# Layer 0 of a window-attention and global-attention kernel laid out as two sides of 64 partitions

### Which function is being tuned?

```python
# layer 0, per image
xw = x.reshape(bn, c, nh, WS, nw, WS).transpose(0, 2, 4, 3, 5, 1).reshape(bn * nh * nw, N, c)
qkv = xw @ qkv_w.T + qkv_b
qn = q / jnp.clip(jnp.linalg.norm(q, axis=-1, keepdims=True), 1e-12)
kn = k / jnp.clip(jnp.linalg.norm(k, axis=-1, keepdims=True), 1e-12)
attn = jax.nn.softmax(jnp.einsum('bhnd,bhmd->bhnm', qn, kn) * scale + bias[None], axis=-1)
out = jnp.einsum('bhnm,bhmd->bhnd', attn, v) ... @ proj_w.T + proj_b
h = jax.nn.relu(_group_norm(x + out, gn1_w, gn1_b, GROUPS))
m = _group_norm(h, mlp_gn_w, mlp_gn_b, GROUPS)
m = jax.nn.relu(jnp.einsum('bchw,ec->behw', m, mlp_w1) + mlp_b1[None, :, None, None])
m = jnp.einsum('behw,ce->bchw', m, mlp_w2) + mlp_b2[None, :, None, None]
z = jax.nn.relu(_group_norm(h + m, gn2_w, gn2_b, GROUPS))
# layer 1, per image: n = 3136 tokens, 4 heads of 16 channels
qkv = jnp.einsum('oc,bchw->bohw', w_qkv, z)
attn = jax.nn.softmax(jnp.einsum('bhdn,bhdm->bhnm', q, k) * scale, axis=-1)
out = jnp.einsum('bhnm,bhdm->bhdn', attn, v).reshape(b, c, h, w)
return jnp.einsum('oc,bchw->bohw', w_proj, out) + z
```

### What does the change do?

The tokens of layer 0 are laid out as two sides: groups 0 to 3 on partitions 0-63, groups 4 to 7 on partitions 64-127. The weights of qk, wval, mlp1, gqk and gv are held twice, once on each side. Products with 64 input channels come in pairs, one on the upper and one on the lower 64 rows of the array, into two PSUM banks; products with 64 output channels (wproj, mlp2) come in pairs on the two column halves, into one bank. `final` uses one 128 x 128 block-diagonal weight. Residuals, statistics, activations and copies of layer 0 work on 128 partitions and half as many columns. The middle tile of z, which lies across the two sides, is copied to `z_mid`. Both halves of an image are now finished together, at the start of the next image, in two blocks of 784 columns by 128 partitions; the store of stage 0 waits until their sums are loaded. The scheduler's durations and its list of steps with a divided array are changed to suit.

```diff
-    "qk": (("PE", 140), ...), "wval": (("PE", 155), ("DVE", 61)), "mlp1": (("PE", 140), ("ACT", 118)),
-    "mlp2": (("PE", 140), ...), "gqk": (("PE", 140), ...), "gv": (("PE", 100), ("DVE", 51)), "scale": (("POOL", 370),),
+    "qk": (("PE", 75), ...), "wval": (("PE", 160), ("DVE", 114)), "mlp1": (("PE", 75), ("ACT", 87)),
+    "mlp2": (("PE", 142), ...), "gqk": (("PE", 75), ...), "gv": (("PE", 65), ("DVE", 70)), "scale": (("POOL", 185),),
...
-SWITCH, TILED, URGENT = 9, ("weigh", "sum", "wscore", "wpv"), 7
+SWITCH, TILED, URGENT = 9, ("weigh", "sum", "wscore", "wpv", "wproj", "qk", "wval", "mlp1", "mlp2", "gqk"), 7
...
-    needs = {**attention_needs(), **finish_needs(1), **finish_needs(0, at("store", 6), at("write", 1))}
+    needs = {**attention_needs(), **finish_needs()}
...
+    needs[at("store", 0)] += [(at("sums", 0), None), (at("sums", 1), None)]
...
+        def group_of(n):
+            return n % 2 * SIDE + n // 2
+        def side(s):
+            return slice(CH * s, CH * s + CH)
+        def span(i):
+            return slice(i * GTOK, (i + 1) * GTOK)
...
                 elif it.kind == "qk":
-                    for j in range(2):
-                        g = 2 * it.i + j
-                        last = mm(PS[:, it.bank + j, 0:GTOK], w_qk0[:], x_w[:, g * GTOK:(g + 1) * GTOK],
+                    for s in range(2):
+                        last = mm(PS[:, it.bank + s, 0:GTOK], w_qk0[side(s), :], x_w[side(s), span(it.i)],
                                   start=True, stop=True)
...
                 elif it.kind == "wval":
                     for w in range(8):
-                        last = mm(PS[0:2 * WTOK, it.bank, w * CH:(w + 1) * CH],
-                                  x_tw[:, w, :, :].rearrange("c a m -> c (a m)"), w_v0[:], start=True, stop=True)
+                        for s in range(2):
+                            last = mm(PS[0:2 * WTOK, it.bank + s, w * CH:(w + 1) * CH],
+                                      x_tw[side(s), w, :, :].rearrange("c a m -> c (a m)"), w_v0[side(s), :],
+                                      start=True, stop=True)
...
                 elif it.kind == "wproj":
-                    mm(PS[0:CH, it.bank, 0:GTOK], w_p0[:], tok_qk[:, g * GTOK:(g + 1) * GTOK], start=True, stop=True)\
-                        .then_inc(s_win_proj, 1)
+                    for s in range(2):
+                        last = mm(PS[side(s), it.bank, 0:GTOK], w_p0[:], tok_qk[:, span(s * SIDE + i)],
+                                  start=True, stop=True)
...
                 elif it.kind == "mlp1":
-                    for e in range(2):
-                        last = mm(PS[:, it.bank + e, 0:GTOK], w_1[:, 128 * e:128 * e + 128],
-                                  tok_qk[0:CH, c * GTOK:(c + 1) * GTOK], start=True, stop=True)
+                    for s in range(2):
+                        last = mm(PS[:, it.bank + s, 0:GTOK], w_1[side(s), 128 * e:128 * e + 128],
+                                  tok_qk[side(s), span(i)], start=True, stop=True)
...
                 elif it.kind == "mlp2":
                     for e in range(2):
-                        last = mm(PS[0:CH, it.bank, 0:GTOK], w_2[:, e, :], hidden[:, 2 * (c % 2) + e, :],
-                                  start=(e == 0), stop=(e == 1))
+                        for s in range(2):
+                            last = mm(PS[side(s), it.bank, 0:GTOK], w_2[:, e, :], hidden[i % 2][:, e, s, :],
+                                      start=(e == 0), stop=(e == 1))
...
                 elif it.kind == "gv":
-                        last = mm(PS[:, it.bank + n_ // 8, (n_ % 8) * CH:(n_ % 8 + 1) * CH],
-                                  z_w[:, tile * 128:(tile + 1) * 128], w_v1[:], start=True, stop=True)
+                    for n in range(4 * it.i, 4 * it.i + 4):
+                        for s in range(2):
+                            z0 = (n + s * (SPLIT + 1)) * 128 - s * HALF
+                            last = mm(PS[:, it.bank + s, n % 4 * CH:(n % 4 + 1) * CH], z_w[side(s), z0:z0 + 128],
+                                      w_v1[side(s), :], start=True, stop=True)
+                    if it.i == 2:
+                        last = mm(PS[:, it.bank, 4 * CH:5 * CH], z_mid[:], w_v1[:], start=True, stop=True)
...
                 elif it.kind == "final":
-                        sl = slice((2 * k + j) * GTOK, (2 * k + j + 1) * GTOK)
-                        last = mm(PS[0:CH, it.bank + j, 0:GTOK], w_p1[:], att[:, sl], start=True, stop=True)
+                        last = mm(PS[:, it.bank + j, 0:GTOK], w_p1[:], att[:, k, span(j)], start=True, stop=True)
```

More of the change, by code:

```diff
@@ L91, in step @@
         needs[this] = [b if isinstance(b, tuple) and not isinstance(b, Step) else (b, None) for b in before]
[L93 to L97, removed]
+    for i in range(SIDE):
+        step(at("xload", i), *([at("xorder", i - 2)] if i >= 2 else []))
+        step(at("xorder", i), at("xload", i))
+        step(at("qk", i), at("xorder", i), *([at("stack", 3)] if attended else []))
@@ L98, in layer0_needs @@
         step(at("spread", i), at("norms"))
-    step(at("sum"), *all_of("qk", 4))
+    step(at("sum"), *all_of("qk", SIDE))
     step(at("norms"), at("sum"))
[L101 to L105, removed]
-        for half in range(2):
[L107 to L113, removed]
+    for n in range(GROUPS):
+        i, later = n // 2, n > 0
+        step(at("kload", n), (at("spread", i), 1), *([(at("wscore", n - 1, 1), 0)] if later else []))
+        step(at("queries", n), at("kload", n))
+        if n % 2 == 0:
+            step(at("twice", i), at("xorder", SIDE - 1), *([(at("wval", i - 1), 0)] if later else []))
+            step(at("wval", i), at("twice", i), *([(at("wpv", n - 1), 0)] if later else []))
+        else:
+            step(at("wproj", i), at("wpv", n), (at("spread", SIDE - 1), 1))
+        for half in range(2):
+            step(at("wscore", n, half), at("queries", n), *([(at("wtrans", n - 1, half), 0)] if later else []))
+            step(at("wexp", n, half), at("wscore", n, half))
+            step(at("wsum", n, half), at("wexp", n, half))
+            step(at("wtrans", n, half), at("wsum", n, half), *([(at("wpv", n - 1), 0)] if later else []))
+        step(at("wpv", n), at("wval", i), at("wtrans", n, 0), at("wtrans", n, 1))
@@ L119, in group_norm @@
         step(at("affine", i), at("gn", i, 1))
-    group_norm(0, *all_of("wproj", GROUPS))
-    for c in range(4):
+    group_norm(0, *all_of("wproj", SIDE))
+    for c in range(2):
         step(at("relu", c), at("affine", 0))
@@ L126, in layer0_needs @@
         step(at("zrelu", c), at("affine", 2))
[L127 to L135, removed]
+    group_norm(1, *all_of("hstats", 2))
@@ new lines, in layer0_needs @@
+    for i in range(SIDE):
+        for e in range(2):
+            step(at("mlp1", i, e), at("mlp_in", i // 2), *([(at("mlp2", i - 2), 0)] if i >= 2 else []))
+        step(at("mlp2", i), at("mlp1", i, 0), at("mlp1", i, 1))
+        step(at("gqk", i), *all_of("zrelu", 2))
+        step(at("piece_m", i), at("gqk", i))
+        step(at("piece_l", i), at("piece_m", i))
+    group_norm(2, *all_of("mlp2", SIDE))
+    step(at("zstore"), *all_of("zrelu", 2))
+    step(at("zmid"), *all_of("zrelu", 2))
@@ L136, in layer0_needs, with finish_needs @@
     for k in range(3):
-        step(at("gv", k), *all_of("zrelu", 4))
+        step(at("gv", k), at("zmid"))
     for h in range(3):
         left = [at("weigh", (2 * h + 2) * TILES - 1)] if attended else []
-        step(at("stack", h), *all_of("piece_l", 4), *left)
+        step(at("stack", h), *all_of("piece_l", SIDE), *left)
         step(at("vcopy", h), *all_of("gv", 3), *left)
     return needs
[L145 to L152, removed]
+def finish_needs():
+    needs = {}
+    for k in range(2):
+        needs[at("sums", k)] = []
+        needs[at("zload", k)] = [(at("final", k - 1), None)] if k else []
+        needs[at("srecip", k)] = [(at("sums", k), None)]
+        needs[at("rden", k)] = [(at("srecip", k), None)]
+        needs[at("rspread", k)] = [(at("rden", k), None)] + ([(at("write", k - 1), None)] if k else [])
+        needs[at("scale", k)] = [(at("rspread", k), None)]
+        needs[at("final", k)] = [(at("scale", k), None), (at("zload", k), None)]
+        needs[at("write", k)] = [(at("final", k), None)]
+    return needs
@@ L194, in earliest_unit @@
     first, period = 18, 13
-    for g in range(GROUPS):
-        base = first + period * g
+    for n in range(GROUPS):
+        base = first + period * n
         for half in range(2):
-            quad[at("wscore", g, half)], quad[at("wtrans", g, half)] = base + 1.5 * half, base + 5 + 1.5 * half
-        quad[at("wval", g)], quad[at("wpv", g)], quad[at("wproj", g)] = base + 3, base + 8.5, base + 10
+            quad[at("wscore", n, half)], quad[at("wtrans", n, half)] = base + 1.5 * half, base + 5 + 1.5 * half
+        quad[at("wval", n // 2)] = quad.get(at("wval", n // 2), base + 3)
```

(64 more changed lines are left out.)

448 lines of the change are left out of this document (221 added, 227 removed).

### Where does the old version spend its time?

One profiled execution on the slowest core, in us unless ns is written; L12 is line 12 of the kernel. 1 busy time (PEld: TensorE's weight loads), 2 busy tenths in 40 slices (PEclk: granted clock), 3 DMA queues, 4 the chain that ended last, 5 costly groups with the idle time before them and its releaser, 6 DMA issues.

```text
span 10119.9 us, 221389 instructions
## 1 busy us (share of the span) xinstructions
PE 9685.7 (96%) x69254; PEld 3807.6 (38%) x69254; DVE 7762.6 (77%) x10052; ACT 6507.8 (64%) x14066; POOL 974.3 (10%) x834
## 2 busy tenths in 40 slices
PE   5899999999999999999999999999999999999998
PEld 2333333333333343333433333333333433333332
DVE  4787777878778787787877778777787877878785
ACT  1466666666666667666666666666666666666676
POOL 3100101010010110101101010010101101011000
PEclk8799999999999999999999999999999999999999
DMA  0202011020110201102011020201102011020100
GB/s 24 35 7 39 10 21 27 6 41 8 22 26 5 42 8 27 21 8 40 7 29 20 9 39 7 37 13 21 27 6 41 9 24 24 5 43 8 25 16 16
DMA packets 109028, 213.92 MB, mean 21 GB/s; under 512 B 52854, under 2 KB 84534, under 8 KB 107706
## 3 DMA queue, kind: packets, MB, share of 16 engines
q1 hardware_dynamic: 107842, 198.78, 12.2%
HBM read 66.03 MB, written 41.47 MB: 11 GB/s over the span
## 4 chain that ended last, share of the span: by engine, by line
PE 83%; DVE 5%; DMA 4%; SPq 3%; issue 2%; ACT 2%; POOL 1%; DVEq 0%; ACTq 0%; POOLq 0%
PE PS L1304 23%; PE PS L1293 21%; PE PS L1159 20%; PE PS L1200 3%; DVE small L945 3%; PE PS L1218 2%; DMA x_in<-in_x 2%; PE PS L1208 2%; PE PS L1248 2%; PE PS L1256 2%; SPq L677 2%; ACT exps L881 1%; PE PS L1282 1%; PE PS L1273 1%; PE PS L1236 1%
## 5 line engine op out<-in xcount | busy, mean ns | idle before, releaser
L881 ACT ACTIVATE exps<-PS 128x392 f32<-128x392 f32 x12800 | 5591.0, 499 | 3029.7 <-PE PS L1293 2919.7
L945 DVE TENSOR_REDUCE small<-PS 128x1 f32<-128x784 f32 x6400 | 5942.3, 967 | 1172.7 <-PE PS L1159 1126.8
L1293 PE MATMUL PS<-q_stack,k_stack 99*128 99x392 bf16 x12800 | 3524.3, 336 | 31.8 <-ACT exps L881 19.3
L1159 PE MATMUL PS<-k_stack,q_stack 96*128 96x392 bf16 x12800 | 3186.0, 338 | 150.8 <-DVE small L945 79.6
L1304 PE MATMUL PS<-exps,v_all 128*32 128x392 f32 x25600 | 2823.2, 513 | 19.4 <-ACT exps L881 13.2
L1293 PEld LDWEIGHTS PS<-q_stack,k_stack 99*128 99x128 bf16 x12800 | 1200.0, 98 | 2418.8 <-ACT exps L881 1566.3
L1159 PEld LDWEIGHTS PS<-k_stack,q_stack 96*128 96x128 bf16 x12800 | 1049.3, 99 | 1728.4 <-DVE small L945 894.1
L1304 PEld LDWEIGHTS PS<-exps,v_all 128*32 128x32 f32 x25600 | 507.5, 108 | 998.5 <-issue 603.0
L780 POOL TENSOR_TENSOR win_scores<-win_scores,small 128x784 f32<-128x784 f32 x256 | 383.8, 1500 | 3351.2 <-DVE small L995 3351.2
L1200 PE MATMUL PS<-kmask,tok_unit 113*64 113x392 f32 (+1 forms) x2048 | 391.5, 506 | 7.5 <-DMA tok_unit<-in_query_ident 7.5
L983 DVE TENSOR_REDUCE small<-PS 128x16 f32<-128x784 f32 x256 | 249.2, 973 | 129.3 <-PE PS L1200 124.8
(11 more groups left out here) (102 smaller groups left out, 3938.5 us busy)
## 6 DMA issues: line engine op xcount, KB each, us to landing
q_stack<-tok_qk SPq DMA_DIRECT2D x320, 98.0 KB, 3.5
k_stack<-tok_qk SPq DMA_DIRECT2D x320, 98.0 KB, 4.2
kmask<-tok_unit SPq DMA_DIRECT2D x1024, 12.2 KB
scratch_att<-o_st SPq DMA_DIRECT2D x512, 26.0 KB
att<-scratch_att SPq DMA_DIRECT2D x33, 392.0 KB
z_half<-scratch_z SPq DMA_DIRECT2D x33, 392.0 KB, 11.1
inv_sums<-scratch_rden SPq DMA_DIRECT2D x132, 98.0 KB, 3.3
out<-inv_sums SPq DMA_DIRECT2D x33, 392.0 KB, 3.7
```

The costliest lines, as they stand in the source:

```text
L881: nc.scalar.activation(exps(u), PS[:, u % SCORE_BANKS, 0:GTOK], ACT.Exp, scale=D1 ** -0.5).then_inc(s_exps, 1)
L945: nc.vector.tensor_reduce(max_parts[:, n_:n_ + 1], slot(), op=ALU.max, axis=AX.XY)\
L1159: last = mm(PS[:, it.bank + j, 0:GTOK], q_stack[0:STACK, stage // 2, tile * 128:(tile + 1) * 128], k_stack[0:STACK, stage // 2, chunk * GT ...
L1293: mm(PS[:, u % SCORE_BANKS, 0:GTOK], k_stack[0:STACK + SHIFT, h, kt * 128:(kt + 1) * 128], q_stack[0:STACK + SHIFT, h, c * GTOK:(c + 1) * ...
```

### What were the times without the change?

| what | value |
|---|---|
| median of the timed runs | 10134.87 us |
| profiled execution, and its span | 10121.69 us, 10119.9 us |
| granted TensorE clock, mean | 0.968 |
| TensorE busy | 9685.7 us (96%) |
| VectorE busy | 7762.6 us (77%) |
| ScalarE busy | 6507.8 us (64%) |
| GpSimd busy | 974.3 us (10%) |
| VectorE reductions of the maxima (L945) | 5942.3 us, 967 ns each |
| TensorE, products of qk (L1173) and of gqk (L1264) | 123.6 us and 102.0 us |
| TensorE, products of wval (L1208) and wproj (L1236) | 210.6 us and 112.7 us |
| TensorE, products of mlp1 (L1248) and mlp2 (L1256) | 199.5 us and 192.5 us |
| TensorE, products of gv (L1273) and final (L1282) | 111.0 us and 117.8 us |
| TensorE waiting, largest: max for the reduction of L945 | 79.6 us |
| TensorE waiting, next: qk for the ordered x of L758 | 61.2 us |

### What was predicted before the run?

The prediction took TensorE to bound the kernel, busy for 9685.7 of 10119.9 us. It summed 10135 - 464 (saved products) + 30 (waits) + 12 (last image's finishes) to about 9710 us, range 9630 to 9830.

### What happened to the run time?

The edit saved 4.0% of the run time.

The kernel after takes 9743.36 us (median of four runs, 9740.52 to 9747.04); the one before took 10145.84 us (median of four, 10125.32 to 10175.44). The ratio is 0.9601, 95% interval 0.9575 to 0.9628: about 4% faster. The prediction of 9710 us, range 9630 to 9830, holds the time; its account of where the time goes holds only in part.

A forecast was written before the change was run, and what follows sets the result against it.

The forecast's parts named there:

- The main step: TensorE bounds the kernel; most TensorE time that layer 0 frees, about 464 us over 16 images, comes off the end.
- the weak step: Pairs on row halves (K = 64, all columns) overlap on TensorE, priced at 0.80 us a pair; no row showed it.
- The rival of 9970 us: Row-half pairs do not overlap; only wproj, mlp2 and final gain, some 11 us per image; no chance of its own.
- The rival of a drain at each change of layout: Some 28 new steps pay up to 0.8 us per image at array layout changes, about 10200 us; slower: 0.03.
- The sum of saved TensorE time: Layer 0 and finish products in eight groups save about 29 us per image, 464 us over 16.
- Mlp2: Layer 0's mlp2 products, as pairs at 0.80 us, go from 11.1 to 6.4 us per image.
- What is given back: Time added back to the forecast: 30 us for waits with the two-slot ring, about 12 us after the last store.
- The width of VectorE's and ScalarE's operations: Residuals, statistics and activations use 128 partitions instead of 64, so these engines should not become the limit; no time given.
- the two slots: The two-slot ring will leave some more waits, for which 30 us are given back.

### Why was the prediction right in its time and not in all its steps?

- **The main step held: TensorE's time for the products of layer 0 and of the finish is what the change saves.** With weights padded so that no pair overlaps and the last projection made once for each side, but layout and wide operations kept, the kernel took 10113.3 us, and 10134.1 us with an order made for it, against 9743.4 for the changed kernel and 10121 to 10146 for the kernel before. That is 370 to 391 of the 402 us of gain, good to about 25 us, as the kernels were timed in different sets of runs. Undone one after the other with the order kept, the pairs on row halves (qk, wval, mlp1, gqk, gv) were worth 216 us, the pairs on column halves (wproj, mlp2) 65, and the halved count of the last projection 89. TensorE's busy time rose by 240, 65 and 85 us in these three steps, while its idle time stayed between 551 and 574 us.
- **That pairs on row halves overlap was called the weak step; it held.** A pair takes 0.86 us now. Two such products in a step of their own took 1.51 us before, and 1.32 us in the changed kernel with padded weights. The Trainium skill says in TensorEngine Tiling (Array Packing), Key Properties, that different tiles can run weight loads and products in parallel; the trace agrees, with 0.86 us against 1.32 to 1.51. The rival of 9970 us, in which only the column pairs and the last projection gain, is excluded; made so by padding, the kernel took 9959.1 us.
- **The rival of a drain at each change of layout, 10200 us, is excluded too, and its sum did not come out.** Its 28 steps at 0.8 us are 358 us over 16 images, which gives about 10070 us from the forecast and about 10330 from the kernel without row pairs. A divided array does cost something once in a step, about 0.25 us by the rows in the last section. But the 64-row and 64-column products of the kernel before had paid it too, and wval, wproj and mlp2 now have half as many steps, so it is no new cost.
- **The sum of saved TensorE time was too small.** It said 464 us at 0.80 us a pair; the eight groups fell by 508.7 us of busy time and TensorE as a whole by 519.9. Mlp2 was furthest off, 75 us forecast and 94 measured: its pairs on column halves take 0.73 us (1.47 / 2), as other pairs of this kind already did before the change.
- **What is given back was mis-sized most.** The prediction gave back 42 us, 30 for waits, a figure with no row behind it, and 12 for the tail. TensorE's idle time rose by 140 us: 88 in the middle stretch, 14 in the tail, 21 in layer 0 of the first image, which got no shorter with 18 us less TensorE work, and 18 in the setup, which had no term. Nearly all of the last is the store of the bias table, which took 18.5 us where it took 2.63, behind first fills of twice the bytes. So 56 us too little were saved and 98 us too little given back. By the profiles the span fell by 380 us where 422 were forecast. That the time came within 33 us of the forecast is in part luck, since the two errors have opposite signs.
- **The width of VectorE's and ScalarE's operations was given no time, and it is worth some.** Neither engine is busiest (7533.6 and 6369.1 of 9740.2 us), as forecast. But with every widened operation of theirs issued once for each side and no overlap, the kernel took 10259.6 us with an order made for it, 125 us more than with wide operations. With the old order kept it took 10525.9, 412.6 us more. A busy share of 77% did not show this.
- **These 125 us do not add to the gain, because the layout costs about as much elsewhere.** The two-sided kernel with nothing overlapped and nothing wide on these two engines is 139 us slower than the kernel before (10259.6 against 10120.6 in the same set of runs), though TensorE is busy for 90 us less. Its first score product starts 45 us later (412.2 against 366.9 us) and its tail is 58.9 us instead of 37.1. The other 66 us or so, in the middle stretch, go with the joint finish and the new order; which of the two was not settled.
- **Where the idle time of the middle stretch comes from is only partly known.** In the changed kernel the last projection waits 64.9 us there for its scaled input, against 0.6 before; the weighing products wait 41.0 us for VectorE's copy of their slot, against 5.3. Qk waits 60.0 us for VectorE, but it had waited 9.6 us for VectorE and 37.9 for the ordered x before, so only 12.5 us of it are new. Placing the last projection later made its wait go and another come (9750.5 us, no gain); placing qk later as well gave 50.7 us. How much of the rest the two slots or the joint finish set is open.

### What carries over to other kernels?

When products have 64 input or output channels, lay the data on both partition halves and issue them in pairs: here the span fell by 380 us for 520 us of TensorE time freed, in a stream in which TensorE is busy for 94 to 96% of the span. Price the new layout's own costs beside it: first fills of twice the bytes in the setup, a finish that is no longer spread out, a longer tail. To undo an overlap in an experiment, zero-padded weights serve well, but two padded products took 1.32 us where two 64-row products had taken 1.51, so the overlap is worth somewhat more than the experiment gives back. And when an experiment changes durations under a fixed schedule, run it again with an order made for the new durations, or the misfit (here 266 of 412 us) is taken for the cost.

### What did the runs show of the hardware?

**A divided array costs something once in a step, whatever the number of products in it.** At full clock, and with weights padded to the full array, two products of 392 columns take 1.32 us to the start of the next step and four take 2.63, so 0.66 us each with nothing on top. Two on 64 rows, one after the other, take 1.51 us, which is 0.19 more than 1.32, and four 2.83, again 0.19 more than four times 0.66. One product of 64 output channels (wproj before the change) takes 0.80 us, 0.14 more. One pair on row halves takes 0.86 us, 0.20 more than one product's 0.66, and two pairs on column halves 1.47, 0.15 more than 1.32. The start of such a step comes 0.26 us after that of the score product ahead of it (1967.17 to 1967.43), where it comes 0.17 us after it for a full-height step (2045.51 to 2045.68), another 0.09 us. Together that is about 0.25 us a step, an estimate from these rows. So it pays to put more pairs into one step.

**Here the lower clock comes with waits and outlasts them.** At the start of an image qk stands behind a wait of 4.16 us and the last projection behind one of 4.59; the next instance of the last projection, 20 us later, stands behind 0.56 us. TensorE in the timeline of the changed kernel (start, duration, operation, idle before):

```profile
1006.91 1.68 PE L1218 MATMUL PS<-x_w,w_qk 64*128 64x392 f32 x4 [4.16 <-DVE tok_qk L1005]
...
1013.61 2.95 PE L1331 MATMUL PS<-att,w_p 128*128 128x392 f32 x4 [4.59 <-POOL att L837]
1016.50 1.68 PE L1218 MATMUL PS<-x_w,w_qk 64*128 64x392 f32 x4
...
1034.56 1.55 PE L1331 MATMUL PS<-att,w_p 128*128 128x392 f32 x4 [0.56 <-DVE small L988]
```

The same work takes 2.95 us in the first place and 1.55 in the second: the granted clock is 0.50 of full speed from 1006.9 to 1018.1 us and 1.00 from 1034.5 to 1036.1, the two levels 1.2 and 2.4 GHz. It fell in the wait of 4.16 us (0.67 on average from 1004.0 to 1006.9 us, with TensorE idle), so it was already low ahead of the one of 4.59, and the pairs of qk on either side of it take 1.68 us, where a pair takes 0.86 at full clock. So an image's start pays for its waits and then for slower products. In layer 0 of the first image, which has no attention beside it, the mean granted clock fell from 0.72 to 0.62 of full speed with 17.9 us less TensorE work, and its length went from 297.8 to 300.5 us; whether the clock is a reason for that was not tried.
